# A decoder layer on eight cores: the experts' down projections in plain fp32, and ScalarE's high parts in another place

## The chip, the cores and the metric

The kernel runs on the 8 cores of one Trainium2 chip. Each core computes one of the eight sequences of the batch with the same program; no core talks to another. The time is the device time of the slowest core in microseconds, the median of several runs. Each core has TensorE (products, into PSUM), DVE (VectorE), ScalarE (ACT), POOL (GpSimd) and SyncE (SP), which issues all the transfers here. Every engine works through its own list in order and waits on semaphores.

## The reference

One decoder layer for x of 8 x 128 x 256, each sub-layer behind a layernorm and added to x:

```
q, k, v = xn @ (codes * scales) + b           # 16 heads of 128; one scale for 32 rows of a column
attn    = softmax(q k^T / sqrt(128)) v;  x += attn @ (wo_codes * wo_scales) + bo
x      += wkv(time_decay, time_first, k = layernorm(x), v = ctx)        # a scan over the 128 positions
x      += ffn(layernorm(x))
ffn:  out = expert_shared(x);  p = softmax(x @ gate_w + gate_b);  top 3 of 7 by p + bias, renormalised
      out += expert_e(x) * weight_e           # for all seven e
expert(x) = (silu(x @ w1) * (x @ wg)) @ w2    # 256 x 256 each
```

## The kernel before

**Weights.** All weights come as 28 chunks of 128 x 1024 fp32 (512 KB): 16 of the attention (LOADS: Q, K, V, O for each of four groups of four heads) and 12 of the experts. An expert's up chunk holds w1 and wg; a down chunk holds the w2 of two experts. UP_AT and DOWN_AT (L42) say where among the twelve each stands. SyncE loads them in order (L256 to L263) into a ring of 14 buffers, `w_st`; from the 15th on it first waits until the chunk that had the buffer has been used.

**Two kinds of products.** Q, K and O are plain fp32 products. V's projection and all expert products are split: an operand is cast to fp32r (its high part), the rest is its low part, and three fp32r passes are added: high by high, and high by low both ways (`split_mm`, L660). ScalarE makes a chunk's high part (`high_part`, L348, recorded as CAST of L355), POOL its low part (`low_part`, L284, recorded at L287). The result goes to `w_s`, a ring of twelve pairs. HIGHS and LOWS (L47, L48) list the order in which they are made, and TensorE waits on w_hi and w_lo by the place in these lists.

**The attention loop.** For each group g TensorE (L778 to L806) projects Q and K (L709), transposes the probabilities of the group before (L734), does the output projection of the group before that (L752), the scores of this group (L726), the attention of the group before (L742) and V's projection. Scales are spread to rows by small products (`spread_scales`, L696), and DVE multiplies each chunk by them in place (`scale`, L483). `spread_scales` of a chunk waits until DVE is through with the chunk that used the same banks before. DVE's list is at L542 to L558: qT, the scaling of V, kT, the scaling of O and of the next Q, maxima of the scores, outputs, the scaling of the next K, normalisation of the probabilities.

**ScalarE's list in that loop** (L397 to L406) is: the high part of V, the copy of the last group's transposed probabilities, and then, in group 2, four expert high parts (HIGH_G2) and in group 3 three more (HIGH_G3), then `softmax_exp` and the copy of v. One more follows the loop and four follow the exponentials of the wkv part. POOL's list (L329 to L343) has the low parts in the order of LOWS, with the two rstd of the later layernorms and the two products of the wkv part between them.

**The experts.** Orders written out by hand (L51 to L53) say what TensorE, ScalarE and DVE do: U is an up projection (six passes of 128x512), t the tanh, h the gated product on DVE, T the two transposes of h, H ScalarE's copy of hT, cast to fp32r, L the low part of hT on DVE (L646), D the down projection, which adds into one bank for all experts. D starts when the high part of hT is there; its last third waits for the low part.

**Warm-up.** `keep_warm` (L757) puts in 9 and 20 products without use where TensorE would be idle around the wkv part.

Of the kernel before, what the change touches and what calls it, by code (L numbers as in the profile page):

```python
# [13 lines left out]
KT = D // P  # L14
# [25 lines left out]


UP_AT, DOWN_AT = (0, 1, 2, 3, 5, 6, 8, 9), (4, 7, 10, 11)  # L42
HIGH_G2, HIGH_G3, HIGH_KEYS, HIGH_X3 = 4, 7, 8, 12
LOW_V3, LOW_X2, LOW_Y = 4, 6, 7


HIGHS = (0, 1, 2, *(NG + l for l in range(HIGH_G2)), 3, *(NG + l for l in range(HIGH_G2, NFFN)))  # L47
LOWS = (0, 1, 2, *(NG + l for l in range(LOW_V3)), 3, *(NG + l for l in range(LOW_V3, NFFN)))  # L48


EXPERTS_TENSOR = "U0 U1 U2 T0 U3 D0 T1 U4 T2 D1 T3 D2 U5 T4 U6 U7 D3 T5 D4 T6 T7 D5 D6 D7".split()  # L51
EXPERTS_SCALAR = "t0 t1 t2 H0 t3 H1 t4 H2 H3 t5 H4 t6 t7 H5 H6 H7".split()
EXPERTS_VECTOR = "h1 L0 h2 h3 L1 L2 h4 L3 h5 L4 h6 h7 L5 L6 L7".split()  # L53

WARM_START, WARM_X1, WARM_X2, WARM_KEYS = 8, 10, 9, 20
EPS = 1e-5
# [17 lines left out]
def load_of(g, m):  # L74

    return LOADS.index((g, m))


def up_load(e):
    return UP_AT[e]  # L80


def down_load(e):
# [3 lines left out]
def decoder_layer(nc, x_in, ctx_in, weights, scales, consts, rows, out):  # L87
    with ExitStack() as stack:
# [10 lines left out]
        def tiles(t):  # L99
# [47 lines left out]
        we = sb("we", [P, NE])  # L147
        th = [sb(f"th{i}", [P, D]) for i in range(2)]
        h = [sb(f"h{i}", [P, D]) for i in range(HS)]

        flat_hT = [spread[:, 16 + 8 * i:24 + 8 * i, :].rearrange("p a b -> p (a b)") for i in range(2 * HS)]
        hT = [[tiles(t) for t in flat_hT[2 * i:2 * i + 2]] for i in range(HS)]

        bc_ps = [bank(f"bc_ps{i}") for i in range(2)]
        q_ps, k_ps, v_ps, s_ps, t_ps, w_ps = (bank(n) for n in ("q_ps", "k_ps", "v_ps", "s_ps", "t_ps", "w_ps"))
# [38 lines left out]
        centre_s, x2c_s, half_s = (sem(n) for n in ("centre_s", "x2c_s", "half_s"))  # L194
        x3T_psum, x3_hi, x3_lo, x3_cp, lg_psum, lg_s, g_max, g_step, g_exp, front_s = (sem(n) for n in (
            "x3T_psum", "x3_hi", "x3_lo", "x3_cp", "lg_psum", "lg_s", "g_max", "g_step", "g_exp", "front_s"))
        up_psum, th_s, zg_s, h_s, hT_psum, h_hi, h_lo, y2_psum, out_s = (sem(n) for n in (
            "up_psum", "th_s", "zg_s", "h_s", "hT_psum", "h_hi", "h_lo", "y2_psum", "out_s"))

        def heads(t):  # L200
            return t.rearrange("p (h c) -> p h c", h=GH)
# [23 lines left out]

        def whole(i):

            return stage(load_of(i, V) if i < NG else FFN + i - NG)

        def scores_at(g, i):  # L230

# [45 lines left out]
        @block.gpsimd  # L277
        def _(pool):
            def rstd_of(k):

                pool.wait_ge(ln_ve, k + 1)
                pool.tensor_tensor(rstd[:], veps[:], mhalf[:], ALU.pow).then_inc(ln_rs, 1)  # L282

            def low_part(i):  # L284
                pool.wait_ge(w_hi, HIGHS.index(i) + 1)
                hi, lo = parts_of(i)
                pool.tensor_tensor(lo[:], whole(i)[:], hi[:].bitcast(F32), ALU.subtract).then_inc(w_lo, 1)  # L287

            def low_parts(a, b):
                for l in range(a, b):  # L290
                    low_part(NG + l)

            pool.memset(ident[:], 0.0).then_inc(pool_cst, 1)
            pool.memset(mhalf[:], -0.5).then_inc(pool_cst, 1)
            pool.memset(tri[:], 1.0).then_inc(pool_cst, 1)
            pool.wait_ge(pool_cst, 3)
            pool.affine_select(out=ident[:], in_=ident[:], compare_op=ALU.not_equal, fill=1.0, base=0,  # L297
                               pattern=[[-1, P]], channel_multiplier=1).then_inc(pool_cst, 1)

            pool.affine_select(out=tri[:], in_=tri[:], compare_op=ALU.is_gt, fill=0.0, base=0,  # L300
                               pattern=[[1, NE], [-1, NE]], channel_multiplier=0).then_inc(pool_cst, 1)
            rstd_of(0)


            pool.wait_ge(ln_x, 1)
            pool.tensor_tensor(spread[:, SPREAD_0:], spread_over(ident[:, SPREAD_0:P // 2], BLK),
                               spread_over(ident[:, P // 2 + SPREAD_0:], BLK), ALU.add).then_inc(spread_rest, 1)

            pool.memset(centre[:, 1], -1.0 / D)
            pool.tensor_scalar(centre[:, 0], ident[:], -1.0 / D, None, ALU.add).then_inc(centre_s, 1)  # L310
            for t in (past_e, past_ev, decay):
                pool.memset(t[:, :, 0], 0.0)
            pool.wait_ge(cst_ld, 16)
            pool.tensor_scalar(bq[:], cst[:, C_BQ:C_BQ + NH], SCALE, None, ALU.mult).then_inc(bq_s, 1)
            first = cst[:, C_FIRST:C_FIRST + KT]
            pool.tensor_scalar(u_own[:], first, 0.0, None, ALU.min)
            pool.tensor_scalar(u_past[:], first, -1.0, 0.0, ALU.mult, ALU.min).then_inc(u_s, 1)
            pool.wait_ge(dec_s, 1)
            pool.tensor_copy(seg(decay), spread_over(dec[:], S)).then_inc(pads, 1)

            low_part(0)
            pool.wait_ge(row_ld, 16)
            pool.tensor_tensor(x[:], x[:], row[:, R_BO:R_BO + D], ALU.add).then_inc(x_bo, 1)
            u = slice(P // 2, P)
            pool.wait_ge(sc_hi, 2)
            pool.wait_ge(x_bo, 1)
            pool.tensor_tensor(sc[1][u], sc_raw[1][u], sc[1][u].bitcast(F32), ALU.subtract).then_inc(sc_lo1, 1)
            pool.wait_ge(sc_lo1, 1)
            low_part(1)  # L329
            low_part(2)  # L330
            low_parts(0, LOW_V3)
            low_part(3)
            low_parts(LOW_V3, LOW_X2)
            rstd_of(1)

            pool.wait_ge(ctx_ld, 16)
            pool.wait_ge(past_s, 1)
            pool.tensor_tensor(seg(past_ev), seg(past_e), ctxT[:], ALU.mult).then_inc(past_v, 1)
            pool.wait_ge(own_s, 1)
            pool.tensor_tensor(own_ev[:], own_e[:], ctxT[:], ALU.mult).then_inc(own_v, 1)  # L340
            low_parts(LOW_X2, LOW_Y)
            rstd_of(2)
            low_parts(LOW_Y, NFFN)  # L343


        @block.scalar
        def _(act):
            def high_part(i):  # L348
                if i < NG:
                    scaled(act, i, V)  # L350
                else:
                    loaded(act, FFN + i - NG)
                if i >= RING:
                    act.wait_ge(v_psum, i - RING + 1)
                act.copy(parts_of(i)[0][:], whole(i)[:]).then_inc(w_hi, 1)  # L355

            def high_parts(a, b):
# [39 lines left out]
            for g in range(NG):  # L397
                if g:
                    high_part(g)
                    copy_pT(g - 1)  # L400
                if g == 2:
                    high_parts(0, HIGH_G2)
                if g == NG - 1:
                    high_parts(HIGH_G2, HIGH_G3)
                softmax_exp(g)
                copy_v(g)  # L406
            copy_pT(NG - 1)
            copy_pT(NG)
            high_parts(HIGH_G3, HIGH_KEYS)
# [12 lines left out]
            for ct in range(KT):  # L422
                a = act.activation(own_e[:, ct, 1:S], keys_ps[:, ct, 1:S], ACT.Exp, bias=u_own[:, ct:ct + 1])
            a.then_inc(own_s, 1)
            high_parts(HIGH_KEYS, HIGH_X3)
            act.wait_ge(x3T_psum, 1)
            act.copy(x3T[0][:], tiles(x3T_ps)).then_inc(x3_hi, 1)
            act.wait_ge(x3_lo, 1)
# [4 lines left out]
            def tanh(e):  # L433
                act.wait_ge(up_psum, e + 1)
                need(act, h_s, e - 1)
                if e == 0:
                    act.wait_ge(half_s, 1)
                act.activation(th[e % 2][:], up_ps[e % 4][:, 0:D], ACT.Tanh, scale=half_r[:]).then_inc(th_s, 1)
                high_parts(HIGH_X3 + e, min(HIGH_X3 + e + 1, NFFN))

            def hT_high(e):
                act.wait_ge(hT_psum, e + 1)
                need(act, y2_psum, e - HS + 1)
                act.copy(hT[e % HS][0][:], tiles(hT_ps[e % HS][:, 0:D])).then_inc(h_hi, 1)

            for step in EXPERTS_SCALAR:
                (tanh if step[0] == "t" else hT_high)(int(step[1]))
# [3 lines left out]
        def _(dve):  # L451
# [188 lines left out]
                dve.wait_ge(zg_s, e + 1)  # L640
                dve.scalar_tensor_tensor(h[e % HS][:], th[i][:], weight, up[:, D:2 * D], mult, mult).then_inc(h_s, 1)

            def hT_low(e):
                dve.wait_ge(h_hi, e + 1)
                i = e % HS
                dve.tensor_tensor(hT[i][1][:], tiles(hT_ps[i][:, 0:D]), hT[i][0][:].bitcast(F32), sub).then_inc(h_lo, 1)  # L646

            gate(0)
            gate(1)
            gated(0)  # L650
            gate(2)
            for step in EXPERTS_VECTOR:
                {"h": gated, "L": hT_low}[step[0]](int(step[1]))
            dve.wait_ge(y2_psum, EXP)
            dve.tensor_tensor(x[:], w_ps[:, 0:D], x[:], add).then_inc(out_s, 1)

# [2 lines left out]
        def _(pe):  # L659
# [194 lines left out]
            first = {"before": lambda kt: kt or pe.wait_ge(x3_hi, 1), "behind": lambda n: n == 2 and gate_logits()}  # L854

            def up(e):
                c = NG + up_load(e)
                pe.wait_ge(w_hi, HIGHS.index(c) + 1)
                need(pe, h_s, e - 3)
                w = parts_of(c)  # L860
# [5 lines left out]

            def h_transposes(e):
                pe.wait_ge(h_s, e + 1)
                need(pe, h_lo, e - HS + 1)
                transposes(hT_ps[e % HS], lambda kt: h[e % HS][:, kt * P:(kt + 1) * P]).then_inc(hT_psum, 1)  # L870

            def down(e):
                c = NG + down_load(e)
                pe.wait_ge(w_hi, HIGHS.index(c) + 1)
                pe.wait_ge(h_hi, e + 1)
                w = parts_of(c)
                at = e % 2 * HALF
                split_mm(w_ps[:, 0:D], [([hT[e % HS][s][:, kt] for s in range(2)],
                                         [w[s][:, at + kt * D:at + (kt + 1) * D] for s in range(2)])
                                        for kt in range(KT)],  # L880
                         (h_lo, e + 1), c, LEFT_LAST, e == 0, e == EXP - 1).then_inc(y2_psum, 1)

            for step in EXPERTS_TENSOR:
                {"U": up, "T": h_transposes, "D": down}[step[0]](int(step[1]))
# [54 lines left out]
```

## Time and profile before

| what | value |
|---|---|
| median of 3 runs | 98.38 us (97.47 to 100.15) |
| profiled execution | 98.61 us |
| its slowest span (core 2) | 96.5 us |
| its fastest span (core 1) | 90.6 us |
| busy on core 2: PE, DVE, POOL, ACT | 84.4, 57.8, 48.0, 39.0 us |
| moved by the transfers | 15.85 MB, mean 164 GB/s |

The profile is one execution, shown for its slowest core unless another is named. PE is TensorE, PEld its weight loads, which overlap the products. Times of rows are microseconds from the span's start. A plain fp32 product in the source appears as two MATMUL records, an fp32r product as one. Ends of products are modelled. The tile names are those of the program with buffer numbers: `w_s4h` is the high part in slot 4 of the ring, which is the first expert chunk; `w_s3` is the fourth V chunk.

### The profile page before, as it was taken

What the parts mean: (1) busy time and instruction counts of PE and PEld (TensorE: products, weight loads), DVE (VectorE), ACT (ScalarE), POOL (GpSimd) and SP (SyncE); (2) the same over time, 40 slices, a digit from 0 to 9 for tenths busy, and PEclk for the clock granted to TensorE, in tenths of its full rate; (3) what the DMA queues carried; (4) which work ended last, traced back from release to release, by engine and by line L of the source; (5) the groups of instructions that cost most, each with busy time, mean ns of one, the idle gap of its engine ahead of it and who ended that gap; (6) DMA issues with size and microseconds to landing.
All of it is one profiled execution on the core that took longest, in us unless ns stands there. A gap on an engine that the chain in (4) does not pass through costs nothing.

```text
span 96.5 us, 1465 instructions; the slowest of 8 cores (90.6 to 96.5 us)
## 1 busy us (share of the span) xinstructions
PE 84.4 (87%) x501; PEld 73.7 (76%) x501; DVE 57.8 (60%) x126; ACT 39.0 (40%) x91; POOL 48.0 (50%) x42
## 2 busy tenths in 40 slices
PE   2999969998899999993059998999999989999990
PEld 2989958897689989893048894986888867888980
DVE  3345298689795878700783077325983599556731
ACT  6200306254253240487446745602982342424320
POOL 4039505461900072099988990002960999991000
PEclk9999999999999999999955599999999999999999
DMA  1969995999999999999600089500000000000001
GB/s 20 243 156 323 266 287 108 230 347 343 359 322 316 348 306 341 372 333 350 245 17 0 3 248 409 212 7 0 0 0 0 0 0 0 0 7 0 0 0 54
DMA packets 5046, 15.85 MB, mean 164 GB/s; under 512 B 688, under 2 KB 1200, under 8 KB 5040
## 3 DMA queue, kind: packets, MB, share of 16 engines
q1 hardware_dynamic: 5040, 15.77, 51.3%
q8 instruction: 4, 0.07, 0.3%
q14 instruction: 2, 0.02, 0.1%
HBM read 15.64 MB, written 0.13 MB: 163 GB/s over the span
## 4 chain that ended last, share of the span: by engine, by line
PE 38%; DMA 27%; DVE 14%; issue 6%; POOL 6%; ACT 4%; SPq 2%; DVEq 0%; ACTq 0%; POOLq 0%
DMA w_st<-weights 27%; PE w_ps L752 6%; PE w_ps L673 6%; PE bc_ps L760 5%; DVE w_st L483 4%; PE q_ps L673 3%; PE bc_ps L673 3%; POOL w_s0l L287 2%; POOL w_s1l L287 2%; PE q_ps L709 2%; ACT s_ps L366 2%; PE bc_ps L696 1%; PE k_ps L673 1%; DVE qT L489 1%; PE t_ps L742 1%
## 5 line engine op out<-in xcount | busy, mean ns | idle before, releaser
L483 DVE TENSOR_TENSOR w_st<-w_st,bc_ps 128x512 f32<-128x512 f32 x26 | 16.6, 682 | 3.7 <-PE bc_ps L696 2.2
L696 PE MATMUL bc_ps<-sc,spread 128*128 128x512 f32 x26 | 10.3, 479 | 5.8 <-DVE w_st L483 5.8
L752 PE MATMUL w_ps<-w_st,oT 128*128 128x256 f32 x32 | 9.6, 443 | 0.0
L696 PEld LDWEIGHTS bc_ps<-sc,spread 128*128 128x128 f32 x26 | 4.4, 209 | 6.6 <-issue 6.6
L282 POOL TENSOR_TENSOR rstd<-veps,mhalf 128x1 f32<-128x1 f32 x3 | 1.7, 560 | 14.7 <-DVE veps L461 14.7
L709 PEld LDWEIGHTS k_ps<-xnf,w_st 128*128 128x128 f32 x64 | 7.7, 191 | 1.4 <-DVE w_st L483 1.2
L709 PE MATMUL k_ps<-xnf,w_st 128*128 128x128 f32 x64 | 7.9, 276 | 1.0 <-DVE w_st L483 1.0
L287 POOL TENSOR_TENSOR w_s2l<-w_st,w_s2h 128x1024 fp32r<-128x1024 f32 x2 | 4.8, 2379 | 7.8 <-ACT w_s2h L355 7.8
L709 PEld LDWEIGHTS q_ps<-xnf,w_st 128*128 128x128 f32 x64 | 7.8, 192 | 0.4
L709 PE MATMUL q_ps<-xnf,w_st 128*128 128x128 f32 x64 | 7.8, 275 | 0.0
L752 PEld LDWEIGHTS w_ps<-w_st,oT 128*128 128x128 f32 x32 | 6.8, 227 | 1.0
L366 ACT ACTIVATE s_ps<-s_ps,nmx 128x128 f32<-128x128 f32 x14 | 4.7, 339 | 7.0 <-DVE nmx L501 5.0
L760 PE MATMUL bc_ps<-sc,spread 128*128 128x512 f32 x29 | 7.2, 400 | 0.0
L287 POOL TENSOR_TENSOR w_s0l<-w_st,w_s0h 128x1024 fp32r<-128x1024 f32 x2 | 4.8, 2394 | 4.4 <-ACT w_s0h L355 4.4
L760 PEld LDWEIGHTS bc_ps<-sc,spread 128*128 128x128 f32 x29 | 5.4, 188 | 1.1
L287 POOL TENSOR_TENSOR w_s1l<-w_st,w_s1h 128x1024 fp32r<-128x1024 f32 x2 | 4.8, 2380 | 2.2 <-ACT w_s1h L355 2.2
L764 PE MATMUL bc_ps<-ident 128*128 128x128 f32 x16 | 3.8, 431 | 1.7 <-POOL ident L297 1.7
L287 POOL TENSOR_TENSOR w_s3l<-w_st,w_s3h 128x1024 fp32r<-128x1024 f32 x2 | 4.8, 2380 | 0.2 <-ACT w_s3h L355 0.2
L764 PEld LDWEIGHTS bc_ps<-ident 128*128 128x128 f32 x16 | 3.5, 331 | 1.7 <-POOL ident L297 1.7
L511 DVE RECIPROCAL rinv<-rsum 128x4 f32<-128x4 f32 (+1 forms) x5 | 0.8, 169 | 6.5 <-ACT s_ps L366 6.5
L726 PEld LDWEIGHTS s_ps<-kT,qT 128*128 128x128 f32 x28 | 4.2, 209 | 0.4
L287 POOL TENSOR_TENSOR w_s4l<-w_st,w_s4h 128x1024 fp32r<-128x1024 f32 x1 | 2.4, 2371 | 4.0 <-ACT w_s4h L355 4.0
(259 smaller groups left out, 205.0 us busy)
## 6 DMA issues: line engine op xcount, KB each, us to landing
w_st<-weights SPq DMA_DIRECT2D x28, 512.0 KB, 15.2
sc_raw<-scales SPq DMA_DIRECT2D x2, 256.0 KB, 6.7
row<-rows SPq DMA_DIRECT2D x1, 135.0 KB, 13.8
x<-x_in SPq DMA_DIRECT2D x1, 128.0 KB, 2.8
ctxT<-ctx_in SPq DMA_DIRECT2D x1, 128.0 KB, 18.4
out<-x SPq DMA_DIRECT2D x1, 128.0 KB, 1.7
cst<-consts SPq DMA_DIRECT2D x1, 33.0 KB, 7.0
```

Source lines behind the costliest of these rows:

```text
L282: pool.tensor_tensor(rstd[:], veps[:], mhalf[:], ALU.pow).then_inc(ln_rs, 1)
L287: pool.tensor_tensor(lo[:], whole(i)[:], hi[:].bitcast(F32), ALU.subtract).then_inc(w_lo, 1)
L366: a = act.activation(at, at, ACT.Exp, bias=nmx[:, i:i + 1], accum_out=rsum[:, i:i + 1])
L483: dve.tensor_tensor(half, half, spread_banks(c)[k][:], mult).then_inc(row_mul, 1)
L489: dve.scalar_tensor_tensor(qT[:], heads(q_ps[:]), SCALE, bias, mult, add).then_inc(q_done, 1)
L673: mm = pe.matmul(out_, l[a], r[b], start=start and n == i == 0, stop=stop and n == len(passes) - 1 and i == len(pairs) - 1)
L696: pe.matmul(spread_banks(c)[k][:], lhs, sc[c // TABLE][:], start=True, stop=True).then_inc(bc_psum, 1)
L709: mm = pe.matmul(ps[:, i * S:(i + 1) * S], w[:, at:at + DH], xnf[:, kt], start=kt == 0, stop=kt == KT - 1)
L726: mm = pe.matmul(scores_at(g, i), qT[:, i], kT[:, i], start=True, stop=True)
L752: mm = pe.matmul(w_ps[:, 0:D], oT[g % 2][:, i], w[:, at[i]:at[i] + D], start=False, stop=g == NG - 1 and i == GH - 1)
L760: pe.matmul(bc_ps[1][:], lhs, sc[0][:], start=True, stop=True)
L764: pe.matmul(bc_ps[1][:, 0:P], ident[:], ident[:], start=True, stop=True)
```

## The change

The down projections are no longer split. `down(e)` reads the loaded chunk and ScalarE's copy of hT (now fp32, in the buffers `oT` that the attention is through with) and does two plain fp32 products. The down chunks get no high and low parts, so there are eight of each, not twelve, and DVE's hT_low goes. ScalarE's expert high parts move: three follow the copy of v in group 2 (they stood, as four, ahead of that group's exp), one stands ahead of group 3's exp (three before), two follow the loop (one before), and two follow the wkv exponentials (four before). POOL makes two ahead of V3's low part (four before), two more ahead of the second layernorm's rstd, two ahead of the third's (one before), and two behind it (five before).

```diff
-HIGH_G2, HIGH_G3, HIGH_KEYS, HIGH_X3 = 4, 7, 8, 12
-LOW_V3, LOW_X2, LOW_Y = 4, 6, 7
+HIGH_G2, HIGH_G3, HIGH_KEYS = 3, 4, 6
+LOW_V3, LOW_X2, LOW_Y = 2, 4, 6
-HIGHS = (0, 1, 2, *(NG + l for l in range(HIGH_G2)), 3, *(NG + l for l in range(HIGH_G2, NFFN)))
+HIGHS = (0, 1, 2, *(NG + l for l in range(HIGH_G2)), 3, *(NG + l for l in range(HIGH_G2, EXP)))
-LOWS = (0, 1, 2, *(NG + l for l in range(LOW_V3)), 3, *(NG + l for l in range(LOW_V3, NFFN)))
+LOWS = (0, 1, 2, *(NG + l for l in range(LOW_V3)), 3, *(NG + l for l in range(LOW_V3, EXP)))
-EXPERTS_VECTOR = "h1 L0 h2 h3 L1 L2 h4 L3 h5 L4 h6 h7 L5 L6 L7".split()
...
-        hT = [[tiles(t) for t in flat_hT[2 * i:2 * i + 2]] for i in range(HS)]
+        hT = [oT[0][:, 0:KT], oT[0][:, KT:GH], oT[1][:, 0:KT]]
...
         def whole(i):
-            return stage(load_of(i, V) if i < NG else FFN + i - NG)
+            return stage(load_of(i, V) if i < NG else FFN + UP_AT[i - NG])
...
             low_parts(LOW_X2, LOW_Y)
             rstd_of(2)
-            low_parts(LOW_Y, NFFN)
+            low_parts(LOW_Y, EXP)
...
                 if g:
                     high_part(g)
                     copy_pT(g - 1)
-                if g == 2:
-                    high_parts(0, HIGH_G2)
                 if g == NG - 1:
                     high_parts(HIGH_G2, HIGH_G3)
                 softmax_exp(g)
                 copy_v(g)
+                if g == 2:
+                    high_parts(0, HIGH_G2)
             copy_pT(NG - 1)
             copy_pT(NG)
             high_parts(HIGH_G3, HIGH_KEYS)
...
-            high_parts(HIGH_KEYS, HIGH_X3)
+            high_parts(HIGH_KEYS, EXP)
...
-                act.copy(hT[e % HS][0][:], tiles(hT_ps[e % HS][:, 0:D])).then_inc(h_hi, 1)
+                act.copy(hT[e % HS][:], tiles(hT_ps[e % HS][:, 0:D])).then_inc(h_cp, 1)
...
-            for step in EXPERTS_VECTOR:
-                {"h": gated, "L": hT_low}[step[0]](int(step[1]))
+            for e in range(1, EXP):
+                gated(e)
...
             def down(e):
-                c = NG + down_load(e)
-                pe.wait_ge(w_hi, HIGHS.index(c) + 1)
-                pe.wait_ge(h_hi, e + 1)
-                w = parts_of(c)
-                at = e % 2 * HALF
-                split_mm(w_ps[:, 0:D], [([hT[e % HS][s][:, kt] for s in range(2)],
-                                         [w[s][:, at + kt * D:at + (kt + 1) * D] for s in range(2)])
-                                        for kt in range(KT)],
-                         (h_lo, e + 1), c, LEFT_LAST, e == 0, e == EXP - 1).then_inc(y2_psum, 1)
+                loaded(pe, FFN + down_load(e))
+                pe.wait_ge(h_cp, e + 1)
+                w = stage(FFN + down_load(e))
+                for kt in range(KT):
+                    at = e % 2 * HALF + kt * D
+                    mm = pe.matmul(w_ps[:, 0:D], hT[e % HS][:, kt], w[:, at:at + D], start=e == kt == 0,
+                                   stop=e == EXP - 1 and kt == KT - 1)
+                mm.then_inc(y2_psum, 1)
```

SyncE's wait for its last load names a count of low parts that follows LOW_V3 (L261): the sixth instead of the eighth.

## Rows read from the trace of the kernel before

**Rows 1.** The page's line of the granted clock in 40 slices, core 2.
```profile
PEclk9999999999999999999955599999999999999999
```
**Rows 2.** The cores: span from first to last instruction, mean granted clock.
```profile
core 1: 90.6 us, clock 1.000
core 2: 96.5 us, clock 0.963
```
**Rows 3.** Waits of core 2: who for whom, us in total, times, longest.
```profile
DVE rinv L511 <- ACT s_ps L366: 6.5, 2, 6.1
```
**Rows 4.** Timeline of core 2: start, us, engine, line, work; idle before in brackets.
```profile
31.63 1.95 PE L709 MATMUL k_ps<-xnf,w_st 128*128 128x128 f32 x16
...
33.39 0.71 PE L696 MATMUL bc_ps<-sc,spread 128*128 128x512 f32 x2
...
37.80 0.68 DVE L501 TENSOR_REDUCE nmx<-s_ps 128x4 f32<-128x512 f32 x1
...
39.70 1.05 ACT L355 CAST w_s4h<-w_st 128x1024 fp32r<-128x1024 f32 x1 [4.54 <-DMA w_st<-weights]
39.72 0.62 PE L673 MATMUL v_ps<-w_s2l,xnTh 128*128 128x512 f32 x2
...
40.18 1.95 PE L709 MATMUL q_ps<-xnf,w_st 128*128 128x128 f32 x16
...
42.34 1.05 ACT L355 CAST w_s6h<-w_st 128x1024 fp32r<-128x1024 f32 x1 [0.26 <-DMA w_st<-weights]
42.44 1.95 PE L709 MATMUL k_ps<-xnf,w_st 128*128 128x128 f32 x16
...
44.04 1.04 ACT L355 CAST w_s7h<-w_st 128x1024 fp32r<-128x1024 f32 x1 [0.66 <-DMA w_st<-weights]
...
46.38 0.59 ACT L373 COPY v<-v_ps 128x512 f32<-128x512 f32 x1
...
47.35 0.68 DVE L489 SCALAR_TENSOR_TENSOR qT<-q_ps,bq 128x512 f32<-128x512 f32 x1
...
47.95 1.28 DVE L483 TENSOR_TENSOR w_st<-w_st,bc_ps 128x512 f32<-128x512 f32 x2
...
49.37 1.19 PE L696 MATMUL bc_ps<-sc,spread 128*128 128x512 f32 x2 [4.99 <-DVE w_st L483]
...
56.60 0.71 PE L696 MATMUL bc_ps<-sc,spread 128*128 128x512 f32 x2
```
**Rows 5.** Timeline of core 1, the same work.
```profile
43.01 1.95 PE L709 MATMUL k_ps<-xnf,w_st 128*128 128x128 f32 x16
...
46.25 0.70 PE L696 MATMUL bc_ps<-sc,spread 128*128 128x512 f32 x2 [1.29 <-DVE w_st L483]
...
50.66 0.71 PE L696 MATMUL bc_ps<-sc,spread 128*128 128x512 f32 x2
...
52.13 0.63 PE L673 MATMUL v_ps<-w_s3l,xnTh 128*128 128x512 f32 x2
```
**Rows 6.** The chain that ended last, core 2: start, us, what.
```profile
44.99 1.51 ACT s_ps L366 x8
...
62.15 2.17 PE w_ps L752 x10
...
89.69 0.71 PE w_ps L673 x6
```
**Rows 7.** Timeline of core 2 around the first down projection.
```profile
80.47 0.48 DVE L641 SCALAR_TENSOR_TENSOR h<-th,we,k_ps 128x256 f32<-128x256 f32 x1
80.61 0.40 PE L673 MATMUL w_ps<-w_s8h,spread 128*128 128x256 f32 x2
...
81.68 0.38 PE L680 MATMUL s_ps<-ident,h 128*128 128x128 f32 x2
```
**Rows 8.** Timeline of core 2's POOL ahead of the third layernorm's rstd.
```profile
69.14 2.42 POOL L287 TENSOR_TENSOR w_s10l<-w_st,w_s10h 128x1024 fp32r<-128x1024 f32 x1
74.91 0.55 POOL L282 TENSOR_TENSOR rstd<-veps,mhalf 128x1 f32<-128x1 f32 x1 [3.34 <-DVE veps L461]
```

More of the change, by code:

```diff
@@ L76, in load_of @@
     return LOADS.index((g, m))
-def up_load(e):
-    return UP_AT[e]
 def down_load(e):
@@ L149, in decoder_layer @@
         h = [sb(f"h{i}", [P, D]) for i in range(HS)]
-        flat_hT = [spread[:, 16 + 8 * i:24 + 8 * i, :].rearrange("p a b -> p (a b)") for i in range(2 * HS)]
-        hT = [[tiles(t) for t in flat_hT[2 * i:2 * i + 2]] for i in range(HS)]
+        hT = [oT[0][:, 0:KT], oT[0][:, KT:GH], oT[1][:, 0:KT]]
         bc_ps = [bank(f"bc_ps{i}") for i in range(2)]
@@ L196, in decoder_layer @@
             "x3T_psum", "x3_hi", "x3_lo", "x3_cp", "lg_psum", "lg_s", "g_max", "g_step", "g_exp", "front_s"))
-        up_psum, th_s, zg_s, h_s, hT_psum, h_hi, h_lo, y2_psum, out_s = (sem(n) for n in (
-            "up_psum", "th_s", "zg_s", "h_s", "hT_psum", "h_hi", "h_lo", "y2_psum", "out_s"))
+        up_psum, th_s, zg_s, h_s, hT_psum, h_cp, y2_psum, out_s = (sem(n) for n in (
+            "up_psum", "th_s", "zg_s", "h_s", "hT_psum", "h_cp", "y2_psum", "out_s"))
         def heads(t):
@@ L351, in high_part @@
                 else:
-                    loaded(act, FFN + i - NG)
-                if i >= RING:
-                    act.wait_ge(v_psum, i - RING + 1)
+                    loaded(act, FFN + UP_AT[i - NG])
                 act.copy(parts_of(i)[0][:], whole(i)[:]).then_inc(w_hi, 1)
@@ L438, in tanh @@
                 act.activation(th[e % 2][:], up_ps[e % 4][:, 0:D], ACT.Tanh, scale=half_r[:]).then_inc(th_s, 1)
-                high_parts(HIGH_X3 + e, min(HIGH_X3 + e + 1, NFFN))
             def hT_high(e):
@@ L641, in gated @@
                 dve.scalar_tensor_tensor(h[e % HS][:], th[i][:], weight, up[:, D:2 * D], mult, mult).then_inc(h_s, 1)
[L643 to L646, printed above, removed]
             gate(0)
@@ L856, in up @@
             def up(e):
-                c = NG + up_load(e)
+                c = NG + e
                 pe.wait_ge(w_hi, HIGHS.index(c) + 1)
@@ L868, in h_transposes @@
                 pe.wait_ge(h_s, e + 1)
-                need(pe, h_lo, e - HS + 1)
+                need(pe, h_cp, e - HS + 1)
                 transposes(hT_ps[e % HS], lambda kt: h[e % HS][:, kt * P:(kt + 1) * P]).then_inc(hT_psum, 1)
             def down(e):
-                c = NG + down_load(e)
-                pe.wait_ge(w_hi, HIGHS.index(c) + 1)
-                pe.wait_ge(h_hi, e + 1)
-                w = parts_of(c)
-                at = e % 2 * HALF
-                split_mm(w_ps[:, 0:D], [([hT[e % HS][s][:, kt] for s in range(2)],
-                                         [w[s][:, at + kt * D:at + (kt + 1) * D] for s in range(2)])
-                                        for kt in range(KT)],
-                         (h_lo, e + 1), c, LEFT_LAST, e == 0, e == EXP - 1).then_inc(y2_psum, 1)
+                loaded(pe, FFN + down_load(e))
[6 more added lines that the diff above has]
+                mm.then_inc(y2_psum, 1)
             for step in EXPERTS_TENSOR:
```

## The prediction

> **What bounds the kernel now.** I read the clock line of the page first: TensorE is granted full clock everywhere except in three slices a little past the middle of the span [rows 1]. Then the cores: the time is the slowest core's, and core 2 needs 96.5 us where core 1 needs 90.6 with the same instructions [rows 2]. The profiled execution took 98.6 us, so 2.1 lie around the slowest span; the median of the three runs is 98.4, and that execution is 0.2 above it. "Within 2%", about what a measurement of this kernel can tell from no change, is 96.4 to 100.3 us.
>
> The waits of core 2 name the place: DVE waits 6.1 us at one go for ScalarE's exp [rows 3]. The timeline shows why. In the third group (g = 2) the row maxima of the scores are there at 37.80 + 0.68 = 38.48, but the exp starts only behind the fourth of four casts, the high parts of expert chunks, each of which waits for its transfer: the first starts at 39.70, the third at 42.34, the fourth at 44.04, and takes 0.95 until the exp can follow at 44.99 [rows 4]. Behind the exp come, in DVE's order, the normalisation, qT of group 3 (47.35) and the scaling of the fourth V chunk (47.95). TensorE ends K's projection at 42.44 + 1.95 = 44.39 and, 4.99 us idle, does its next product (L696) at 49.37 [rows 4]. The low clock lies right behind this hole and nowhere else [rows 1]. From that pair of L696 to the next pair core 2 needs 56.60 - 49.37 = 7.23 us [rows 4]; core 1, whose hole is 1.29 us, needs 50.66 - 46.25 = 4.41 for the same work [rows 5]. So the hole costs core 2 about 5 us directly and 2.8 through the clock.
>
> In the last stage the chain of waits stays on TensorE from the first down projection to the last: up projections, transposes and down projections follow each other. What is added to a down projection there is paid in full.
>
> **The change, part by part.**
>
> *The exp moves ahead of the high parts.* On core 2 it can start at 38.5. It takes 1.51 us [rows 6]: done at 40.0. V's product of group 2 ends at 39.72 + 0.62 = 40.34, so v is copied (0.59) by 40.9. The normalisation took 0.85 behind the exp (46.50 to 47.35), so it is over before Q's product ends at 40.18 + 1.95 = 42.13. Then qT goes, and 0.60 behind its start the scaling of V (1.28): 42.76 to 44.04 [rows 4]. The next L696 pair can follow on K's projection as it did in group 2, where it started 33.39 - 31.63 = 1.76 us behind that projection's start: at 42.44 + 1.76 = 44.20, with V's scaling just done [rows 4]. Gain on core 2: 49.37 - 44.20 = 5.2 us. On core 1: 43.01 + 1.76 = 44.77 against 46.25, a gain of 1.5 [rows 5].
>
> *The clock.* If the hole is gone I take core 1's pace for that stretch: 2.8 us more on core 2, nothing on core 1. The bounds are 0 (the low stretch comes anyway) and 2.8; I take 2.8, because core 1 kept full clock with 1.29 us of idle, and the idle left is shorter.
>
> *What stands behind the three high parts now.* ScalarE's wait for the expert transfers is not gone, it stands ahead of V3's high part and the copy of pT. Core 2: three casts 0.95 apart behind 40.9, the third not before its transfer (42.34): done at 43.9. V3's scaled chunk is there at 44.04, its high part (1.05) at 45.1. The copy of pT needs the transposes, which come behind L696's 0.7, so from 44.9 to about 45.3. It waits for nothing. The one further cast ahead of group 3's exp (its chunk landed by 44.04) ends at about 47, when TensorE ends project_out's eight records (0.22 each [rows 6]) and starts the scores. Cost 0. If the third transfer came over 0.7 us later this cover would be gone, and each us beyond would count. POOL: its low parts take 2.4 us each [rows 8]; the first expert chunk's from 42.0, the second's, then V3's until 49.1. TensorE wanted V3's low part 52.13 - 46.25 = 5.88 us behind L696 on core 1 [rows 5], so here at 50.1; slack 1.0, cost 0.
>
> *High and low parts dropped (12 to 8 of each).* ScalarE loses four casts of 1.05, POOL four low parts of 2.4. Behind the attention ScalarE makes two casts instead of one while it waits for the second layernorm; cost 0, without that cover 1. POOL now makes two low parts where one stood (69.14 to 71.56) ahead of the last rstd, which was made at 74.91 after 3.34 us of idle: the second ends at 73.9, slack 1.0 [rows 8]; cost 0. SyncE's queue: its last load waits for the sixth instead of the eighth low part, V3's both times, which comes earlier; the loads behind project_out(1) go some 5 us earlier on core 2 and are wanted only in the last stage. Nothing.
>
> *Down projections as plain fp32.* Per expert six fp32r products of 128x256 go, 0.71 us together [rows 6]; two fp32 ones come. Each of these is two MATMUL records: ten records, for five products of the same shape in the output projection, take 2.17 us [rows 6], so 0.434 a product and 0.87 a down projection: 0.15 more. The Trainium skill, FP8 and Floating Point Precision, section TensorE Precision Notes, says that true fp32 needs four passes through the array, which speaks against this change: estimated by four passes for three, the eight would add 1.9 us in place of 1.2. The trace agrees in direction, with the smaller figure.
> The low part of hT goes, eight DVE operations. It mattered once: the first down projection stopped for it, and from its start to the next transpose it took 81.68 - 80.61 = 1.07 us [rows 7]. Now 0.87, a gain of 0.20, and the transpose finds h1 made (80.95). The other seven add 7 x 0.15 = 1.05. ScalarE's copy of hT keeps its length, and the chain never ran through it. Sum: +0.8. The bounds: if a record cost the 0.12 of an fp32r one, 8 x (0.48 - 0.71) = -1.8; if each of the last four downs also had to wait for ScalarE, by about the 0.4 of such a copy (v, twice its size, takes 0.59 [rows 4]), +0.8 + 1.6 = +2.4. I take +0.8, from the row of the same shape.
>
> **The sum.** Core 1: 90.6 - 1.5 + 0.8 = 89.9. Core 2: 96.5 - 5.2 - 2.8 + 0.8 = 89.3. Core 1 is then the slowest, as its projection of K runs 0.6 us later than core 2's. With the 2.1 around it: **92.0 us**, 6.5% under the median. Its own range: 90.6 (the downs cost less than nothing) to 93.3 (a slack used up, or the downs near their upper bound).
>
> **The rivals.**
> 1. *A part of the hole stays, at V3's low part.* A core with late transfers makes the first expert high part late, and POOL, serial at 2.4, has V3 behind two others. For it: a slack of only 1.0, and the third pass of V's product holds up all that follows. Against: the first chunk had landed at 39.70, 1.2 us before ScalarE can use it. Lateness of 3.2 us beyond that costs 1.0 more than all slack, and 1.4, half of core 2's loss, if the clock falls for a shorter while: 94.4. Chance 0.12.
> 2. *The low clock comes anyway,* somewhat later, since the shorter waits between probabilities and transposes remain. Against: core 1 has them at its full pace. 92.0 + 2.8 = 94.8. Chance 0.06.
> 3. *The change doesn't free the exp:* something other than the casts held it. Against: it starts as the fourth cast lets go, 6.5 us behind the maxima. Then only the downs count: 98.6 + 0.8 = 99.4. Chance 0.03.
> 4. *Slower: the stall moves whole to ScalarE's wait behind v's copy.* Place: the third expert transfer, with V3's high part, pT's copy and, through them, the whole of the rest queued behind it. The change has 6.6 us to give before it is no gain (98.6 to 92.0), and 2 more make it slower by over 2%: the transfer would have to land 0.7 + 8.6 = 9.3 us later than at 42.34, at 51.6, for 100.6. The chunks go through one queue in unchanged order, and on core 2, the slowest, it was there at 42.34. Chance 0.02.
> 5. *Small waits spread over group 3,* as DVE's work meets TensorE's in another order, eat 4.5 us of it: 96.5, no change. Nothing in the rows asks for it. Chance 0.03.
>
> The forecast has the other 0.74. Faster by over 2%: 0.74 + 0.12 + 0.06 = 0.92. Within 2%: 0.03 + 0.03 = 0.06. Slower: 0.02. The range takes in the forecast's own 90.6 to 93.3 and rival 1, and ends at 94.6.
>
> **What would show it.** Right: in the changed profile ScalarE's exp of group 2 starts within 0.1 us of the maxima on every core; TensorE has no hole over 0.7 us between K's projection of group 3 and the next L696; its clock is full there; slowest and fastest core lie within 2.5 us; each down has four MATMUL records of 128x256 and 0.87 us in the chain; the last stage is 0.8 us longer. Wrong: a wait of TensorE for the low part w_s3l or for pT in group 3 (rivals 1 and 4), a low clock there (rival 2), records longer than 0.22, or TensorE waiting for copies of hT in the last downs.

## The result and the profile after

| | us |
|---|---|
| forecast | 92.0 (90.6 to 94.6) |
| measured, median of 4 runs | 91.49 (91.25 to 91.77) |
| before beside it, median of 4 runs | 98.45 |
| ratio | 0.9325, 95% interval 0.9246 to 0.9404 |
| profiled execution, slowest span (core 2) | 91.68, 90.0 |

The change is faster by 6.7%. Ratios leave out the executions in which the cores of one die ran slower at a lower clock, and those over 1.5% above the fastest of the same kernel; the medians include all of them.

The cores of the changed kernel: span and mean granted clock.

```profile
core 1: 88.4 us, clock 1.000
core 2: 90.0 us, clock 1.000
...
core 4: 87.8 us, clock 1.000
```

The two cores answer to [rows 2]. The eight lie within 2.2 us, and the clock that was 0.963 on core 2 is full. The slowest core is no longer one that had a stall; it is one that reached group 3 a little later than the others: on each of the eight, the span ends 46.9 to 47.1 us behind the start of K's projection of group 3.

The changed kernel's timeline of core 2, the stretch of [rows 4].

```profile
38.26 0.68 DVE L491 TENSOR_REDUCE nmx<-s_ps 128x4 f32<-128x512 f32 x1
...
38.98 0.34 ACT L357 ACTIVATE s_ps<-s_ps,nmx 128x128 f32<-128x128 f32 x1 [3.37 <-DVE nmx L491]
...
41.32 1.05 ACT L346 CAST w_s4h<-w_st 128x1024 fp32r<-128x1024 f32 x1
42.27 1.05 ACT L346 CAST w_s5h<-w_st 128x1024 fp32r<-128x1024 f32 x1
...
42.90 1.95 PE L694 MATMUL k_ps<-xnf,w_st 128*128 128x128 f32 x16
43.22 1.05 ACT L346 CAST w_s6h<-w_st 128x1024 fp32r<-128x1024 f32 x1
43.24 1.28 DVE L473 TENSOR_TENSOR w_st<-w_st,bc_ps 128x512 f32<-128x512 f32 x2
44.55 1.05 ACT L346 CAST w_s3h<-w_st 128x1024 fp32r<-128x1024 f32 x1 [0.28 <-DVE w_st L473]
...
44.66 0.70 PE L681 MATMUL bc_ps<-sc,spread 128*128 128x512 f32 x2
...
47.12 2.36 POOL L280 TENSOR_TENSOR w_s3l<-w_st,w_s3h 128x1024 fp32r<-128x1024 f32 x1
...
49.07 0.71 PE L681 MATMUL bc_ps<-sc,spread 128*128 128x512 f32 x2
...
50.32 0.41 PEld L658 LDWEIGHTS v_ps<-w_s3l,xnTh 128*128 128x128 f32 x2
```

The exp starts 0.04 us behind the maxima (38.26 + 0.68 = 38.94), where it had waited 6.5. K's projection starts at 42.90 and the next product of L681 (L696 before) at 44.66, 1.76 us later; before it was 49.37 - 42.44 = 6.93 [rows 4]. From there to the next pair it is 4.41 instead of 7.23. On this core the three casts follow the copy of v with no wait for a transfer, the high part of V3 follows DVE's scaling at once, and its low part ends at 49.48, 0.84 us before TensorE loads the first operand of the pass that needs it (50.32). On cores 4 and 7 the third cast does wait for its transfer, 1.32 and 0.62 us, and TensorE is not held up by it.

The chain that ended last, last stage: before, then after.

```profile
73.87 1.62 PE q_ps L673 x6
...
81.33 0.51 PE w_ps L673 x2
...
91.78 2.16 PE w_ps L673 x18
93.95 0.42 DVE x L655
```

```profile
66.33 1.62 PE q_ps L658 x6
...
73.24 0.86 PE w_ps L863 x4
...
82.25 0.86 PE w_ps L863 x4
...
84.64 2.61 PE w_ps L863 x12
87.27 0.42 DVE x L640
```

Each down projection is four records and 0.86 to 0.87 us, where it was six and 0.71 to 0.72 [rows 6]. From the first up projection to the final addition the stage took 93.95 - 73.87 = 20.08 us and takes 87.27 - 66.33 = 20.94: 0.86 more. On all eight cores it is 20.06 to 20.10 before and 20.89 to 20.94 after.

### The profile page after: what moved, and what is told of

Read it like the earlier page. It is cut to its first block, busy times and chain, and to the rows that moved or that the text cites. A ratio compares the mean times of both kernels' runs of the same rounds, so it can differ in the third digit from the quotient of the medians.

```text
span 90.0 us, 1413 instructions; the slowest of 8 cores (87.8 to 90.0 us)
## 1 busy us (share of the span) xinstructions
PE 83.1 (92%) x485; PEld 72.5 (81%) x485; DVE 54.8 (61%) x118; ACT 35.0 (39%) x87; POOL 38.5 (43%) x38
## 4 chain that ended last, share of the span: by engine, by line
PE 76%; DVE 11%; DMA 4%; issue 3%; ACT 1%; POOL 1%; DVEq 0%
PE q_ps L694 8%; PE w_ps L863 8%; PE bc_ps L681 7%; PE w_ps L737 7%; PE k_ps L694 6%; PE bc_ps L745 5%; PE v_ps L658 5%; PE bc_ps L658 5%; DMA sc_raw<-scales 4%; PE w_ps L755 4%; DVE w_st L473 4%; PE t_ps L727 3%; PE s_ps L711 3%; PE q_ps L658 3%; PE k_ps L658 2%
## 5 line engine op out<-in xcount | busy, mean ns | idle before, releaser
L681 PE MATMUL bc_ps<-sc,spread 128*128 128x512 f32 x26 | 9.8, 457 | 1.5 <-DVE w_st L473 0.9
L737 PE MATMUL w_ps<-w_st,oT 128*128 128x256 f32 x32 | 7.9, 379 | 0.0
L863 PE MATMUL w_ps<-w_st,oT 128*128 128x256 f32 x32 | 7.9, 379 | 0.0
L863 PEld LDWEIGHTS w_ps<-w_st,oT 128*128 128x128 f32 x32 | 5.8, 190 | 0.7
L737 PEld LDWEIGHTS w_ps<-w_st,oT 128*128 128x128 f32 x32 | 5.7, 190 | 0.6
L681 PEld LDWEIGHTS bc_ps<-sc,spread 128*128 128x128 f32 x26 | 4.2, 200 | 2.2 <-issue 2.2
L280 POOL TENSOR_TENSOR w_s2l<-w_st,w_s2h 128x1024 fp32r<-128x1024 f32 x1 | 2.4, 2365 | 7.8 <-ACT w_s2h L346 7.8
L755 PEld LDWEIGHTS w_ps<-ident 128*128 128x128 f32 x20 | 4.1, 308 | 0.2
L280 POOL TENSOR_TENSOR w_s1l<-w_st,w_s1h 128x1024 fp32r<-128x1024 f32 x1 | 2.4, 2370 | 4.2 <-ACT w_s1h L346 4.2
L755 PE MATMUL w_ps<-ident 128*128 128x128 f32 x20 | 4.0, 387 | 0.0
```

Source lines behind the costliest of these rows:

```text
L681: pe.matmul(spread_banks(c)[k][:], lhs, sc[c // TABLE][:], start=True, stop=True).then_inc(bc_psum, 1)
L737: mm = pe.matmul(w_ps[:, 0:D], oT[g % 2][:, i], w[:, at[i]:at[i] + D], start=False, stop=g == NG - 1 and i == GH - 1)
L755: pe.matmul(w_ps[:, 0:P], ident[:], ident[:], start=True, stop=True)
L863: mm = pe.matmul(w_ps[:, 0:D], hT[e % HS][:, kt], w[:, at:at + D], start=e == kt == 0, stop=e == EXP - 1 and kt == KT - 1)
```

## Experiments

**The two halves apart.** The first kernel is the changed one with ScalarE's and POOL's order of before.

```diff
-HIGH_G2, HIGH_G3, HIGH_KEYS = 3, 4, 6
-LOW_V3, LOW_X2, LOW_Y = 2, 4, 6
+HIGH_G2, HIGH_G3, HIGH_KEYS = 4, 6, 7
+LOW_V3, LOW_X2, LOW_Y = 4, 6, 7
...
+                if g == 2:
+                    high_parts(0, HIGH_G2)
                 if g == NG - 1:
                     high_parts(HIGH_G2, HIGH_G3)
                 softmax_exp(g)
                 copy_v(g)
-                if g == 2:
-                    high_parts(0, HIGH_G2)
```

> The changed kernel with the list of ScalarE in the order of before: four expert high parts stand ahead of group 2's exp again, two ahead of group 3's; POOL has four low parts ahead of V3's. The down projections stay plain fp32. Theory (the order is the whole gain, the plain products cost): the hole of TensorE behind K's projection of group 3 is back, 5 us on the cores whose fourth transfer is late, the clock falls behind it, and the last stage is 0.8 us longer: 98.45 + 0.8 = 99.2 us. Rival (the dropped high and low parts and DVE's low part of hT carry part of the gain): below 97.5 us.

Measured: 98.8 us, ratio 1.0075 (1.0031 to 1.0119) to the kernel before, on a chip where that has 97.98. So +0.7, within 0.3 to 1.2, where the forecast had 0.8 from the downs. The timeline of its core 0:

```profile
43.04 1.04 ACT L346 CAST w_s7h<-w_st 128x1024 fp32r<-128x1024 f32 x1 [0.24 <-DMA w_st<-weights]
43.99 0.34 ACT L357 ACTIVATE s_ps<-s_ps,nmx 128x128 f32<-128x128 f32 x1
...
48.37 1.19 PE L681 MATMUL bc_ps<-sc,spread 128*128 128x512 f32 x2 [5.16 <-DVE w_st L473]
...
54.57 0.71 PE L681 MATMUL bc_ps<-sc,spread 128*128 128x512 f32 x2
```

The hole is back, behind the fourth cast. The parts that were dropped on ScalarE, POOL and DVE bring no gain by themselves.

The second kernel is the one before with only the order changed.

```diff
-HIGH_G2, HIGH_G3, HIGH_KEYS, HIGH_X3 = 4, 7, 8, 12
-LOW_V3, LOW_X2, LOW_Y = 4, 6, 7
+HIGH_G2, HIGH_G3, HIGH_KEYS, HIGH_X3 = 3, 5, 8, 12
+LOW_V3, LOW_X2, LOW_Y = 2, 5, 7
...
-                if g == 2:
-                    high_parts(0, HIGH_G2)
                 if g == NG - 1:
                     high_parts(HIGH_G2, HIGH_G3)
                 softmax_exp(g)
                 copy_v(g)
+                if g == 2:
+                    high_parts(0, HIGH_G2)
```

> The kernel before with only the order changed: the high parts stand behind the copy of v in group 2 (three; two ahead of group 3's exp, three behind the loop, four behind the wkv exponentials), two low parts ahead of V3's, five ahead of the second rstd, two ahead of the third. The down projections stay split. Theory: the hole is gone, the clock stays full, and the downs keep 0.72 us each and the 0.2 us stop of the first: 91.5 - 0.8 = 90.7 us, faster than the changed kernel. Rival (the change needs the dropped parts to make room on ScalarE and POOL): POOL or ScalarE late for rstd, for V3 or for the experts, 92 us or more.

Measured: 90.81 us, ratio 0.9278 (0.9215 to 0.9341). The twelve high and low parts found their room: the order alone gives the whole gain. Its ratio is below the change's 0.9325, but the two intervals overlap, so the two were measured again side by side, on another chip.

> The changed kernel once more, as the measure for the other runs on the same chip: 91.5 us.

> The kernel before with only the order changed, once more beside the changed kernel. Theory: 0.7 to 0.8 us faster than the changed kernel on the same chip, the price of the plain down projections in the last stage. Rival (the difference of the first measurement was the spread of the slowest core): within 0.3 us of it.

Measured: 91.48 and 91.37 us, ratios 0.9241 (0.9186 to 0.9295) and 0.9211 (0.9157 to 0.9264) to a before of 99.29. These times do not tell the two apart: they lie within 0.3 us, as the rival said. The spans do tell them apart. Over the executions that the ratios compare, the slowest span is 89.9 us for the changed kernel and 89.2 for the order alone, and the mean span of the eight cores 88.8 and 88.1. And the stage itself, in the chain of the order-only kernel:

```profile
66.39 1.62 PE q_ps L673 x6
...
84.28 2.17 PE w_ps L673 x18
86.47 0.42 DVE x L655
```

is 86.47 - 66.39 = 20.08 us against 20.9 in the changed kernel. So the plain downs cost 0.84 us in the last stage of every core.

Part of this comes back outside the spans. The time of an execution less its slowest span is 1.67 to 1.90 us in all 37 executions of the kernels whose eight downs are plain (the changed one and its variants), and 2.01 to 2.27 in all 79 of the kernels that keep split downs, the kernel before among them. The means here are 1.72 and 2.08, so 0.36 of the 0.84 is given back. What shrinks there is open. The number of instructions is not it: a variant of the changed kernel below has 1477, more than the 1465 of the kernel before, and still 1.72, and one with the first down plain and seven split has 2.08. In the medians the price of the plain downs shows as 0.1 here and as 0.7 between the first measurements of the two, which were not taken side by side.

**The low part of hT at the first down.** The order-only kernel with the first down plain.

```diff
-EXPERTS_VECTOR = "h1 L0 h2 h3 L1 L2 h4 L3 h5 L4 h6 h7 L5 L6 L7".split()
+EXPERTS_VECTOR = "h1 h2 h3 L1 L2 h4 L3 h5 L4 h6 h7 L5 L6 L7".split()
...
-                act.copy(hT[e % HS][0][:], tiles(hT_ps[e % HS][:, 0:D])).then_inc(h_hi, 1)
+                act.copy(hT[e % HS][0][:] if e else oT[0][:, 0:KT], tiles(hT_ps[e % HS][:, 0:D])).then_inc(h_hi, 1)
...
+                if e == 0:
+                    w = stage(FFN + down_load(0))
+                    for kt in range(KT):
+                        mm = pe.matmul(w_ps[:, 0:D], oT[0][:, kt], w[:, kt * D:(kt + 1) * D], start=kt == 0, stop=False)
+                    mm.then_inc(y2_psum, 1)
+                    return
...
```

> The order-only kernel with the first down projection alone in plain fp32, its hT copied in fp32 and without DVE's low part; the other seven stay split. Theory: the first down takes 0.87 us instead of 1.07 with its stop, so 0.2 us less than the order-only kernel: 90.6 us, the fastest of the four, though 0.2 us is about what the measurement can tell. In the trace the time from the first down's start to the next transpose is the clearer sign. Rival (the stop moves to the second transpose or to the next low part of hT): no gain.

Measured: 91.04 us, ratio 0.9192 (0.9140 to 0.9244), mean span 87.8 us, the lowest of the three on that chip, though the intervals of the ratios overlap. Its chain:

```profile
66.55 1.62 PE q_ps L673 x6
...
73.44 0.86 PE w_ps L879 x4
74.52 1.39 PE q_ps L673 x6
...
86.42 0.42 DVE x L655
```

The stage is 86.42 - 66.55 = 19.87 us, 0.21 under 20.08, and from the first down to the next transpose it takes 0.86 on every core instead of 1.07. One plain down is worth 0.2, seven more cost 1.05: the change took both. By the stage and the mean span this kernel beats the changed one (19.87 to 20.94, 87.8 to 88.8 us); its median is 0.4 lower, and it is faster than the one before by 8%.

**The price of a down, doubled.** The changed kernel with each down's products done twice.

```diff
-                for kt in range(KT):
+                for kt in (0, 1, 0, 1):
...
-                                   stop=e == EXP - 1 and kt == KT - 1)
+                                   stop=e == EXP - 1 and kt == KT - 1, skip_group_check=True)
```

> The changed kernel with every down projection's two plain fp32 products done twice, so the result is not the layer's. Theory (the last stage is TensorE from end to end and a plain down costs 0.87 us): 8 x 0.87 = 6.9 us more, 98.4 us. If a down cost 0.96 us, as four passes for the three of 0.72 would make it: 7.7 us more, 99.2. Rival (part of a down lies under other work): 4 us more or less, 95.5.

Measured: 98.6 us, 7.1 over the changed kernel's 91.5, which was not measured beside it. In the chain the downs come as

```profile
66.80 1.62 PE q_ps L658 x6
...
73.70 1.73 PE w_ps L863 x8
...
89.40 5.20 PE w_ps L863 x24
94.62 0.42 DVE x L640
```

and the stage takes 94.62 - 66.80 = 27.82 us, 6.9 more than 20.94, which is 8 x 0.86. So every down lies on the path in full, and a down costs 0.86, not the 0.96 that the expectation set against it.

**The clock.** The kernel before with products put into the hole.

```diff
+FILL = 16
...
+            def fill_hole(n):
+                pe.wait_ge(o_done, g - 1)
+                lhs = spread[:, 0:P // BLK, :].rearrange("p a b -> p (a b)")
+                for _ in range(n):
+                    pe.matmul(t_ps[:], lhs, sc[0][:], start=True, stop=True)
...
                 project_T(g, K, k_ps, k_psum, k_done)
+                if g == NG - 1:
+                    fill_hole(FILL)
```

> The kernel before with 16 products of 128x512 without use put behind K's projection of group 3, into a bank that is free there. The waits stay, TensorE is idle for 1.4 us instead of 5. Theory (2.8 us of the change are the clock): full clock behind the hole, 4.4 us instead of 7.2 from that pair of L696 to the next on the cores with the large hole, and 2.3 us more on the cores with the small one: slowest core 93.7, time 95.8 us. Rival (the 2.8 us come from something else that is late with the hole): 98.4 us or a little more.

Measured: the median of the ten executions is 97.05 us, 0.9% under the 97.98 of the kernel before on that chip. The times fall into groups. In three executions every core shows a mean clock of 0.997 or more, and they took 95.1 to 95.8 us with a slowest span of 93.0 to 93.7, where the forecast was 95.8 and 93.7. In six the slowest core shows 0.977 to 0.982 and the time is 96.7 to 97.6; in the tenth two cores are at 0.84 and it is 103.8. The ratio of 0.9755 (0.9690 to 0.9821) goes by the first three alone: it says what the fill gives where every core keeps full clock, and not what it gives as a rule. The timeline of core 2:

```profile
41.06 1.95 PE L710 MATMUL k_ps<-xnf,w_st 128*128 128x128 f32 x16
...
42.77 3.89 PE L762 MATMUL t_ps<-sc,spread 128*128 128x512 f32 x16
48.10 0.70 PE L697 MATMUL bc_ps<-sc,spread 128*128 128x512 f32 x2 [1.45 <-DVE w_st L484]
...
52.51 0.71 PE L697 MATMUL bc_ps<-sc,spread 128*128 128x512 f32 x2
```

DVE's data come as late as ever, at 48.10, 7.0 us behind K's projection (41.06), but the next pair follows in 52.51 - 48.10 = 4.41 us at the full 2.4 GHz. In the kernel with the hole back, core 0 had 5.2 us of idle, was then granted 1.2 GHz for a while, and took 54.57 - 48.37 = 6.20 for the same work. So the term is the clock's.

How long TensorE was idle does not settle alone whether the clock falls. Core 3 of the kernel with the hole back, then core 5 of the kernel before:

```profile
45.92 0.70 PE L681 MATMUL bc_ps<-sc,spread 128*128 128x512 f32 x2 [2.50 <-DVE w_st L473]
...
50.33 0.71 PE L681 MATMUL bc_ps<-sc,spread 128*128 128x512 f32 x2
```

```profile
45.24 0.70 PE L696 MATMUL bc_ps<-sc,spread 128*128 128x512 f32 x2 [2.04 <-DVE w_st L483]
...
51.34 0.71 PE L696 MATMUL bc_ps<-sc,spread 128*128 128x512 f32 x2
```

The first was idle for 2.50 us, kept full clock and took 4.41; the second was idle for 2.04, fell (a mean of 0.57 from 46 to 50 us) and took 6.10. In the filled kernel core 0, whose fourth transfer came later still, was idle for 2.6 us behind the fill, fell to 1.2 GHz and took 6.09. That core alone makes this profiled execution 97.6 us; the others have spans of 90.9 to 92.6. In the five other executions with a slowest core at 0.977 to 0.982 there is no trace to show where its clock fell, but core 0's stall here leaves 0.981.

**What comes after the exp.** The kernel before with the one statement moved and all counts kept.

```diff
-                if g == 2:
-                    high_parts(0, HIGH_G2)
                 if g == NG - 1:
                     high_parts(HIGH_G2, HIGH_G3)
                 softmax_exp(g)
                 copy_v(g)
+                if g == 2:
+                    high_parts(0, HIGH_G2)
```

> The kernel before with the one statement moved: its four expert high parts stand behind the copy of v in group 2, and all counts stay (three high parts ahead of group 3's exp, four low parts ahead of V3's). Theory (POOL's order is the next limit, rival 1 of the prediction): the exp is free, but V3's low part comes behind four others, some 4.7 us later than in the changed kernel, with a slack of 1.0 there: TensorE waits about 3.7 us for it in V's projection of group 3. 90.7 + 3.7 = 94.4 us at full clock, up to 97 if the clock falls behind that wait. Rival (POOL has room): 90.7 to 91.5 us.

Measured: 95.49 us, inside the expected stretch, ratio 0.9755 (0.9690 to 0.9821). The timeline of its core 5:

```profile
47.97 2.40 POOL L287 TENSOR_TENSOR w_s7l<-w_st,w_s7h 128x1024 fp32r<-128x1024 f32 x1
...
48.61 0.63 PE L673 MATMUL v_ps<-w_s3h,xnTl 128*128 128x512 f32 x2
50.32 2.35 POOL L287 TENSOR_TENSOR w_s3l<-w_st,w_s3h 128x1024 fp32r<-128x1024 f32 x1
...
52.72 1.22 PE L673 MATMUL v_ps<-w_s3l,xnTh 128*128 128x512 f32 x2 [3.48 <-POOL w_s3l L287]
```

On seven of the eight cores the third pass of V's product starts 3.87 to 3.89 us behind the record before it, where 0.23 is its place in the stream: a wait of 3.65 us against 3.7 expected. On six of those the clock falls behind it; core 2, with the same wait, keeps it full. So two thirds of what the order can give hang on the counts (a ratio of 0.9755 for one of 0.9278): with POOL's four low parts ahead of V3's, the stall leaves the exp and turns up in POOL.

The same place in the changed kernel, in a smaller dose.

```diff
-LOW_V3, LOW_X2, LOW_Y = 2, 4, 6
+LOW_V3, LOW_X2, LOW_Y = 3, 4, 6
```

> The changed kernel with three expert low parts ahead of V3's low part on POOL instead of two. Theory (the slack ahead of V3's low part is 0.9 us): V3's low part ends 2.4 us later, TensorE waits 1.5 us for it in V's projection of group 3: 93.0 us, with full clock. Rival (the slack is larger, or the wait is made good later): 91.5 to 92 us.

Measured: ratio 0.9340 (0.9244 to 0.9435), or 92.7 us on a chip with a before of 99.29; the median is 93.62. The timeline of its core 5:

```profile
50.14 0.62 PE L658 MATMUL v_ps<-w_s3h,xnTl 128*128 128x512 f32 x2
51.95 0.73 PE L658 MATMUL v_ps<-w_s3l,xnTh 128*128 128x512 f32 x2 [1.20 <-POOL w_s3l L280]
```

The third pass starts 1.55 to 1.70 us behind its neighbour, a wait of 1.35 on this core; POOL's part takes 2.36, so 1.0 us of it was slack, as the prediction had it. In the profiled execution all cores kept full clock behind a wait of this size; in another one core shows 0.982 and the time is 94.6 us.

## Why the prediction held, point by point

- *The exp moves ahead.* Expected: start within 0.1 us of the maxima; measured 0.04. Expected: L696 1.76 us behind K's projection; measured 1.76 to 1.77 on all eight cores.
- *The clock.* Expected: core 1's 4.41 us from pair to pair on every core; measured 4.40 to 4.41 in the first profile. That the missing 2.8 us were the clock was argued from two cores; the filled hole shows it. In the kernel before, the cores other than 0 and 2 lost 1.5 to 1.8 us to it, and core 1 nothing.
- *Behind the three high parts.* Expected no cost, and a slack of 1.0 us at V3's low part. No cost was seen in the profile above. The slack there is 0.84 up to the load of the operand, and 1.0 by the kernel with three low parts first. Rival 1 also exists: in the second profile of the changed kernel one core of eight had its first expert chunk late,

```profile
42.57 1.05 ACT L346 CAST w_s4h<-w_st 128x1024 fp32r<-128x1024 f32 x1 [2.17 <-DMA w_st<-weights]
...
48.35 2.39 POOL L280 TENSOR_TENSOR w_s3l<-w_st,w_s3h 128x1024 fp32r<-128x1024 f32 x1
...
50.80 0.74 PE L658 MATMUL v_ps<-w_s3l,xnTh 128*128 128x512 f32 x2 [0.62 <-POOL w_s3l L280]
```

  and TensorE waited 0.62 us, after 4.91 us from pair to pair where the other cores have 4.4 (core 0, 89.8 us, level with the slowest core). It is one core of the sixteen in the two profiles.
- *POOL ahead of the last rstd.* Slack expected 1.0, idle measured 1.04 us (core 2); [rows 8] had 3.34.

```profile
67.38 0.55 POOL L275 TENSOR_TENSOR rstd<-veps,mhalf 128x1 f32<-128x1 f32 x1 [1.04 <-DVE veps L451]
```

- *Dropped high and low parts: nothing.* The order-only kernel has all twelve and the same spans but for the downs; the plain downs alone gain nothing.
- *The downs.* Expected +0.8; the stage grew by 0.84. The first down fell from 1.07 [rows 7] to 0.86, the others rose by 0.15. Doubling them added 8 x 0.86.
- *What missed: the position of a core.* Core 1 was named as the slowest core to come; it was 88.4 us, and core 2 had 90.0 instead of 89.3. The step that failed is taking a core's position at group 3 from one profile: K's projection started at 43.01 on core 1 before and at 41.45 after, on core 2 at 42.44 and 42.90, and no core keeps its rank. The arrival of the first loads may be the reason; it was not tested. The maximum over the eight came out right (90.0 for 89.9) because the latest of the eight starts was nearly the same in the two profiles, 43.01 and 42.94, on different cores. The sum could not know that, so this agreement is luck.
- *What missed: the time around the slowest span.* The sum carried the 2.1 us of the kernel before over without asking whether the change touches it. It was 1.7, as in every kernel with eight plain downs. That is 0.4 of the 0.5 between forecast and median, and it hides nearly half of what the downs cost.

The prediction's claim that the change as a whole is a gain held, but the gain is the order's: 7.1 to 7.8 us less by the order (ratios 0.9278 and 0.9211 of 97.98 and 99.29), 0.84 more in the spans by the plain downs, 0.36 of it given back outside them.

## What to carry to other kernels

Ask of every wait in an in-order queue what stands behind it: four casts that nobody needed for over 20 us held up the one exp that the next group needed, and the engine named in the waits (DVE for ScalarE) was two steps away from the transfer that was late. When such a block is moved, the next serial engine (here POOL, with the low parts) has to be reordered with it, or it inherits the stall (here two thirds of the gain). And before trading three short passes for two longer products because other engines get rid of work, look whether those engines are on the path at all: here they were not, except once.

## What the runs showed of the hardware that was not expected

- A wait of TensorE costs more than its length when the clock falls behind it, and the same program shows both cases on different cores of one execution: 5.2 us of idle was followed by 6.20 us for a stretch that takes 4.41 at full clock, 2.50 us by 4.41. The length alone does not decide: 2.04 us of idle on one core of the kernel before was followed by 6.10, and a wait of 3.65 us left core 2 of the kernel with the bare order at full clock.
- Products without use in the hole save that part on most cores although they make cores with a small hole later. It takes only one core that falls all the same to lose most of it: 95.1 to 95.8 us in the three executions where none fell, 97.05 in the median of all ten, 97.98 without the fill.
- The time around the slowest span is not a constant of the chip but belongs to the program: 1.67 to 1.90 us with eight plain downs, 2.01 to 2.27 with split ones, in 116 executions without an overlap. The cause is open.
- The kernel before differs more from one measurement to the next (98.45 and 99.29 us) than the changed one beside it (91.49 and 91.48). The transfers that ScalarE waited for ahead of the exp are now covered, which may be the reason; it was not tested, and the order-only kernel, which covers them too, measured 90.81 and 91.37 on two chips.
